# One block for both layers: the second layer's first MLP moved into the first layer's last rounds

### Which function is being tuned?

```python
def _L0_attn_a_ref(x, ...):          # x: 16 x 512 x 128; 16 heads of 64, segments of 32 rows
    ...
    def step(carry, inp):            # scanned over the 16 segments, in order
        mem, z = carry
        ...
        out = beta * mem_out + (1.0 - beta) * sdpa
        mem = mem + jnp.einsum('bhnk,bhnv->bhkv', sk, v_s - prev_v)
        z = z + sk.sum(axis=2)
        return ((mem, z), out)

def _L0_ffn_ref(x, ln_g, ln_b, attn_w, attn_b, gate_w, w1, b1, w2, b2, next_w, next_b):
    ...
    x_attn = _layernorm(x_flat, ln_g, ln_b) @ attn_w + attn_b + x_flat
    g = x_attn.reshape(MICRO_BATCHES, E, tpe, Dx)
    h = jax.nn.gelu(jnp.einsum('metd,edf->metf', g, w1) + b1[None, :, None, :], approximate=False)
    y = jnp.einsum('metf,efd->metd', h, w2) + b2[None, :, None, :]
    out = jax.nn.gelu(y @ next_w + next_b, approximate=False)
    ...

x = x + _L0_attn_a_ref(_layernorm(x), ...)
x = x + _L0_ffn_ref(_layernorm(x), ...)      # the first MLP
...                                          # causal attention with 16 heads of 8, then the MLP again
```

### What does the change do?

There is one block. The first layer's last three rounds are called from the second layer's engine programs, with points in VectorE's and TensorE's rounds at which the first MLP of batch 0 is put in: its statistics, normalization, transposes, up products, then the down and the next product behind the last output product. This MLP alone uses banks 6 and 7. VectorE fills the value tensor b_va inside the second of these rounds and the split tensor b_st behind the last one. SyncE loads batches 0 to 3 once tile 60 is stored. Tensors that the first layer has done with early (weights, rotary products, queries) lie under the second layer's b_x, MLP tensors and b_va; the others are freed after the last round. The load of batch 4 onward, the rest of the second layer and the loop of the first are as they were.

```diff
+    finals = {}
+    if True:
         def sb(name, shape, dt=F32):
-            return ctx.enter_context(nc.sbuf_tensor(name, shape, dt))
+            return ctx.enter_context(nc.sbuf_tensor(name, shape, dt, side="right"))
+
+        def sb_early(name, shape, dt=F32):
+            return early.enter_context(nc.sbuf_tensor(name, shape, dt))
 
         def sem(name):
             return ctx.enter_context(nc.semaphore(name))
 
         xres = sb("a_xres", [P, NG, D])
-        xout = sb("a_xout", [P, NG, D])
+        wq = sb_early("a_wqkv", [P, 3 * INNER])
+        rc = sb_early("a_rc", [P, 2, 2, INNER])
+        rn = sb_early("a_rn", [P, 2, INNER])
+        ex = sb_early("a_ex", [P, 2, INNER])
+        xin = sb_early("a_xin", [P, NG, D])
+        xhat = sb_early("a_xhat", [P, D])
+        xnT = sb_early("a_xnT", [P, P])
+        sq = sb_early("a_sq", [P, 2, INNER])
+        qT = sb_early("a_qT", [P, HP, P])
+        kT = sb_early("a_kT", [P, HP, BG, 2, SEG])
...
@@ -165,23 +169,21 @@
-        block = ctx.enter_context(nc.Block())
-
         def run(eng, iteration):
-            def step(i, g, s):
+            def step(i, g, s, *between):
                 def stage(ahead, do, *args):
                     t, tg, ts = i + ahead, (g + ahead) % NG, s + (g + ahead) // NG
                     if not isinstance(t, int) or 0 <= t < NT:
                         do(t, tg, ts, *args)
-                iteration(stage, i)
-            for i in range(NT - NG, NT):
-                step(i, i % NG, i // NG)
+            step(NT - NG, 0, NSEG - 1)
+            return lambda i, *between: step(i, i % NG, i // NG, *between)
...
+            def store_last(g):
                 store((NSEG - 1) * NG + g, g, NSEG - 1)
 
-            for g in range(NG):
+            def stored_last(g):
                 sp.wait_ge(s_st[g], 16 * NSEG + 16)
+                sp.wait_ge(s_v, NT)
+
+            finals["sync"] = store_last, stored_last
...
-            def iteration(stage, i):
+            def iteration(stage, i, between=None):
                 stage(3, make_xhat)
                 stage(0, add_mem, 1)
                 stage(1, transpose_p)
                 stage(0, add_x)
+                if between:
+                    between("x added")
                 stage(1, read_num)
                 stage(1, add_mem, 0)
+                if between:
+                    between("memory added")
                 stage(4, row_stats)
                 if isinstance(i, int) and i == -3:
                     dve.wait_ge(s_late, LATE_ALL)
                 stage(3, rope_products, 0)
                 stage(2, softmax_head)
+                if between:
+                    between("maximum taken")
                 stage(3, rope_products, 1)
                 stage(2, read_prev)
                 stage(2, softmax_sum)
 
             fill()
-            run(dve, iteration)
...
-            def iteration(stage, i):
+            def iteration(stage, i, between=None):
...
                 stage(2, scores)
                 stage(1, attend)
+                if between:
+                    between("attend")
...
                 stage(1, update, 1)
                 stage(1, output)
+                if between:
+                    between("output")
                 stage(2, read_num, 0)
                 stage(4, transpose_x)
                 stage(2, read_num, 1)
+                if between:
+                    between("read")
                 stage(3, transpose_key)
                 stage(4, project_q)
                 stage(2, update, 0)
+                if between:
+                    between("update")
                 stage(4, project_k)
 
-            run(pe, iteration)
+            finals["tensor"] = run(pe, iteration)
+
+        def early_read(eng):
+
+            for read in (s_tqr, s_tkr, s_sq, s_sk):
+                eng.wait_ge(read, NT)
+
+        def features_read(eng):
+            eng.wait_ge(s_tsq, NT)
+            eng.wait_ge(s_S, NT)
+
+        def previous_read(eng):
+            eng.wait_ge(s_tk, NT)
+
+        return finals, early_read, features_read, previous_read
+
 
...
-        build_attn_a(*FIRST_LAYER.pop(), begin)
-
         XS = 8
         NTI_W = 3 * BANK
+        VS = 3
+        ps = ctx.enter_context(nc.psum_tensor("ps", [P, 8, BANK], F32))
+        xout = sb("a_xout", [P, NG, D])
+        s_x = [sem(f"xin{k}") for k in range(4)]
+        block = ctx.enter_context(nc.Block())
+        held, early = ExitStack(), ExitStack()
...
+        first, early_read, features_read, previous_read = build_attn_a(*FIRST_LAYER.pop(), begin, block, ps, xout, held, early)
+        early.close()
         X = sb("b_x", [P, XS, NC, D])
...
-        block = ctx.enter_context(nc.Block())
+        def mlp_bank(b, m, j=0):
+
+            return (0 if run_of[m, b] else 6) + j % 2
 
         def flow(iteration):
             for i in range(-AHEAD, B + BEHIND):
                 def stage(ahead, do, *args):
-                    if 0 <= i + ahead < B:
-                        do(i + ahead, *args)
+                    b = i + ahead
+                    if 0 <= b < B and not (b == 0 and do.__name__.startswith("mlp_") and args[0] == 0):
+                        do(b, *args)
                 iteration(stage, i)
+
+        flows = {}
         @block.sync
         def _(sp):
...
+            store_last, stored_last = first["sync"]
+            store_last(0)
+            stored_last(0)
+            for b in range(4):
+                sp.dma_start(X[:, b], x1[b].rearrange("(c p) d -> p c d", p=P)).then_inc(s_x[b], 16)
+            for g in range(1, NG):
+                store_last(g)
+            for g in range(1, NG):
+                stored_last(g)
...
-            nc.vector.tensor_copy(cols[:], ps[:, 0, 0:NVEC]).then_inc(s_cols, 1)
-
-            def fill():
+            def fill_values():
                 for to, of in ((idb, idf), (idh, idhf), (maskb, maskf), (maskTb, maskTf)):
                     nc.vector.tensor_copy(to[:], of[:]).then_inc(s_set, 1)
-                for zero in (va, st):
-                    nc.vector.memset(zero[:], 0.0).then_inc(s_fill, 1)
-                dve.wait_ge(s_fill, 2)
-
+                features_read(dve)
+                nc.vector.memset(va[:], 0.0).then_inc(s_fill, 1)
+                dve.wait_ge(s_fill, 1)
                 nc.vector.memset(va[:, :, :, :, DB:DB + 1].rearrange("p s c h v -> p (s c h) v"), 1.0).then_inc(s_fill, 1)
+
+            def fill_splits():
+                nc.vector.memset(st[:], 0.0).then_inc(s_fill, 1)
+                dve.wait_ge(s_fill, 3)
                 for c in range(NC):
                     nc.vector.memset(st[:, c, 1, :, SROW:SROW + MROW], 1.0).then_inc(s_fill, 1)
 
@@ -1009,7 +994,7 @@
                 if n > 0:
                 dve.wait_ge(s_fo, n + 1)
-                nc.vector.tensor_tensor(pre[:], ps[:, 0, :].rearrange("p (c d) -> p c d", c=NC),
+                nc.vector.tensor_tensor(pre[:], ps[:, mlp_bank(b, m), :].rearrange("p (c d) -> p c d", c=NC),
...
@@ -1123,8 +1108,6 @@
                 stage(0, maximum, 1, 10)
                 stage(-1, gather, 3)
                 stage(2, mlp_rows, 0)
-                if i == -2:
-                    fill()
...
-            flow(iteration)
+            def beside_63(at):
+                if at == "memory added":
+                    dve.wait_ge(s_const, CONSTS)
+                    early_read(dve)
+                    nc.vector.memset(half[:], -0.5).then_inc(s_set, 1)
+                    mlp_stats(0, 0)
+                if at == "maximum taken":
+                    mlp_normal(0, 0)
+                    mlp_rows(0, 0)
+
+            def beside_64(at):
+                if at == "x added":
+                    dve.wait_ge(s_cT, 1)
+                    nc.vector.tensor_copy(cols[:], ps[:, 7, 0:NVEC]).then_inc(s_cols, 1)
+                if at == "memory added":
+                    fill_values()
+
+            first["vector"](NT - 3, beside_63)
+            first["vector"](NT - 2, beside_64)
+            first["vector"](NT - 1)
+
+            def begin_flow():
+                fill_splits()
+                mlp_bias(0, 0)
+                flow(iteration)
+
+            flows["vector"] = begin_flow
...
-            flow(iteration)
+            pool.wait_ge(s_set, 1)
+            mlp_scale(0, 0)
+            for i in range(NT - 3, NT):
+                first["gpsimd"](i)
+            mlp_add(0, 0)
+
+            flows["gpsimd"] = iteration
...
-            act.wait_ge(s_cols, 1)
 
             def mlp_keep_rows(b, m):
                 act.wait_ge(s_xlT, run_of[m, b] + 1)
-                nc.scalar.activation(xlT[:], ps[:, 0, :], ACT.Identity, bias=cols[:, C_B:C_B + 1], scale=cols[:, C_G:C_G + 1]).then_inc(s_xlTc, 1)
+                nc.scalar.activation(xlT[:], ps[:, mlp_bank(b, m), :], ACT.Identity, bias=cols[:, C_B:C_B + 1], scale=cols[:, C_G:C_G + 1]).then_inc(s_xlTc, 1)
...
-            flow(iteration)
+            act.wait_ge(s_cols, 1)
+            mlp_keep_rows(0, 0)
```

(196 more changed lines are left out.)

23 lines of the change are left out of this document (2 added, 21 removed).

### What did one profiled run look like?

One profiled execution on the slowest core, in us unless ns is written; L12 is line 12 of the kernel. 1 busy time (PEld: TensorE's weight loads), 2 busy tenths in 40 slices (PEclk: granted clock), 3 DMA queues, 4 the chain that ended last, 5 costly groups with the idle time before them and its releaser, 6 DMA issues. The chain is left out here.

```text
span 2558.0 us, 99413 instructions
## 1 busy us (share of the span) xinstructions
PE 2339.4 (91%) x44225; PEld 1488.6 (58%) x44225; DVE 1899.9 (74%) x3499; ACT 1702.1 (67%) x1973; POOL 1216.7 (48%) x984
## 2 busy tenths in 40 slices
PE   5999999989999998999999737899999999999986
PEld 3677767766667776776777614444444444444442
DVE  5777767767777776777777537788888888888871
ACT  4666566655666665666666314688888888888874
POOL 5566656656656665666666311333333333333331
PEclk8999999999999999999999867999999999999998
DMA  2000000000000000000000010001100001000000
GB/s 49 13 13 13 11 12 12 13 14 11 12 12 13 13 12 14 11 13 12 13 12 23 25 30 5 23 23 34 32 27 27 27 27 32 23 23 28 18 20 16
DMA packets 73837, 48.46 MB, mean 19 GB/s; under 512 B 8075, under 2 KB 69174, under 8 KB 73398
## 3 DMA queue, kind: packets, MB, share of 16 engines
q1 hardware_dynamic: 73398, 41.95, 5.7%
HBM read 32.77 MB, written 8.39 MB: 16 GB/s over the span
## 5 line engine op out<-in xcount | busy, mean ns | idle before, releaser
L1080 DVE TENSOR_REDUCE b_nm<-b_ps 128x2 f32<-128x1024 f32 (+2 forms) x352 | 385.5, 1120 | 73.7 <-PE b_ps L1483 72.8
L518 PE MATMUL a_ps<-a_wqkv,a_xnT 128*128 128x512 f32 x768 | 385.1, 625 | 2.5 <-issue 1.8
L1316 ACT ACTIVATE b_PT<-b_ps 128x1024 f32<-128x1024 f32 (+1 forms) x384 | 325.0, 881 | 40.1 <-PE b_ps L1504 38.7
L1200 POOL TENSOR_SCALAR_AFFINE_SELECT b_PT<-b_PT 128x768 f32<-128x768 f32 x128 | 137.9, 1077 | 382.2 <-ACT b_PT L1316 382.2
L391 POOL TENSOR_TENSOR a_rc<-a_rc,a_rn 128x1024 f32<-128x1024 f32 x128 | 304.1, 2376 | 32.8 <-DVE a_rn L295 32.8
L348 DVE TENSOR_TENSOR a_mem<-a_ps,a_mem 128x1040 f32<-128x1040 f32 x128 | 158.9, 1241 | 194.4 <-PE a_ps L596 194.4
L542 PE MATMUL a_ps<-a_mem,a_sT 64*32 64x65 f32 x16384 | 215.6, 226 | 30.2 <-issue 26.0
L542 PEld LDWEIGHTS a_ps<-a_mem,a_sT 64*32 64x32 f32 x16384 | 179.9, 106 | 63.2 <-issue 47.8
L462 ACT ACTIVATE a_kT<-a_ps 64x1024 f32<-64x1024 f32 x128 | 130.2, 1018 | 109.7 <-PE a_ps L506 109.0
L518 PEld LDWEIGHTS a_ps<-a_wqkv,a_xnT 128*128 128x128 f32 x768 | 134.1, 194 | 112.9 <-issue 100.9
L319 DVE STREAM_TRANSPOSE a_pT<-a_pn 32x512 f32<-32x512 f32 x256 | 179.3, 700 | 3.5 <-POOL a_pn L404 0.9
(11 more groups left out here) (160 smaller groups left out, 5368.5 us busy)
## 6 DMA issues: line engine op xcount, KB each, us to landing
b_w<-in_L_ffn_w_dram SPq DMA_DIRECT2D x64, 256.0 KB, 3.1
a_xin<-in_L_attn_a_x_dram SPq DMA_DIRECT2D x64, 64.0 KB
a_xres<-in_L_attn_a_x_dram SPq DMA_DIRECT2D x64, 64.0 KB
x_dram<-a_xout SPq DMA_DIRECT2D x64, 64.0 KB
b_x<-x_dram SPq DMA_DIRECT2D x16, 256.0 KB, 2.9
out_dram<-b_x SPq DMA_DIRECT2D x16, 256.0 KB, 2.5
a_wqkv<-in_L_attn_a_w_qkv_dram SPq DMA_DIRECT2D x4, 256.0 KB, 5.6
b_QT<-b_mT SPq DMA_DIRECT2D x64, 12.0 KB
```

What stands on the lines that cost most here:

```text
L518: last = nc.tensor.matmul(ps[:, b0 + j, :], xnT[:], wq[:, c:c + 512], start=True, stop=True)
L1080: nc.vector.tensor_reduce(nm[:, 0, c, h:h + 2 * np_].rearrange("p (h b) -> p b h", b=2), S, AX.X, ALU.max, negate=True).then_inc(s_Sc[half ...
L1316: nc.scalar.activation(PT[:, G % 2, h:h + 2, PT_AT[k]:PT_AT[k] + w], ps[:, b0:b0 + 2, 0:w], ACT.Exp, scale=float(DB) ** -0.5).then_inc(s_T ...
```

### How fast was the old version?

| | |
|---|---|
| time, median of 3 runs | 2555.96 us (2552.23 to 2567.09) |
| the profiled execution | 2559.7 us, span 2558.0 us, mean granted TensorE clock 0.968 |
| TensorE busy | 2339.4 us, 91% |
| VectorE busy | 1899.9 us, 74% |
| ScalarE busy | 1702.1 us, 67% |
| GpSimd busy | 1216.7 us, 48% |
| stretch 1460 to 1480 us | of 20 us: PE 9.53, VectorE 4.38, ScalarE 1.02 busy; clock 0.69 |
| stretch 1480 to 1500 us | of 20 us: PE 1.88, VectorE 12.03, ScalarE 0.78 busy; clock 0.50 |
| stretch 1500 to 1520 us | of 20 us: PE 13.20, VectorE 1.94, ScalarE 5.92 busy; clock 0.76 |

### Did it help?

The edit saved 1.5% of the run time.

| | before | after |
|---|---|---|
| time, median of 4 runs | 2558.53 us (2552.23 to 2567.09) | 2515.6 us (2513.8 to 2518.86) |
| ratio, with its 95% interval | | 0.9851 (0.9822 to 0.9881) |
| profiled execution, span | 2558.0 us | 2515.5 us |
| mean granted TensorE clock | 0.968 | 0.978 |

What follows compares the result with a forecast made beforehand. The prediction took a single chain between the two layers to bound the kernel there: 43.3 - 5.8 - 5.2 - 1.0 = 31.3 us saved. It forecast 2525 us, range 2514 to 2538.

Steps and rivals of the forecast that it cites:

- What bounds the place: Between the two layers neither engine is full; the kernel follows one chain, and all later work starts from its end.
- What is removed: From the first layer's last sum to batch 0's bias sum b_pre, 43.3 us lie on the path.
- What remains: From the start of the down products to the bias sum b_pre, 5.8 us stay on the path.
- The fill of b_va beside the last tile hides: VectorE's 5.2 us fill falls while TensorE attends the last tile, and should cost nothing.
- What the MLP adds to the last rounds: Transposes and first up product delay the last tile by 5.2 us, third and fourth up products by about 1 us.
- The sum: 43.3 us on the path less 5.8, 5.2 and 1.0 us gives 31.3 us saved, lasting to the end.
- The strongest way to the other side: Tensors' new places slow the first layer's 64 rounds; 0.7 us each costs 45 us, about 2570 us; slower: chance 0.03.

Runs made afterwards that it cites:

- one block alone: Changed kernel with batch 0's whole MLP and VectorE's fills put back behind the last round, early store and load kept; 2546.69 us, ratio 0.997 to the kernel before.

### Why was the prediction right, and which term was too large?

The main cause of the gain is the 43.3 us between the first layer's last row sum and the bias sum of batch 0's MLP, a path with hardly any other work beside it, which shrank to 4.8 us; the bias sum came 38.9 us earlier and the kernel took 2515.6 us instead of 2558.5. Put back in steps, that path measured 4.8 us in the changed kernel, 23.5 us with the MLP behind the last round, 36.9 us with VectorE's fills ahead of it too (one block alone), and 43.3 us before. So the overlap of the MLP is 18.7 us and the fills are 13.4 us. The last step is 6.4 us: 5.9 us for the block's end with store and load, and 0.5 us for up products that ran faster.

- What bounds the place: right. A single chain ran there, and all later work started from its end: the second layer's sums moved by 40.1 us at the first batch and 40.2 us at the last.
- What is removed, 43.3 us: right.
- What remains, forecast 5.8 us: measured 4.8. From the first down product to the bias sum it is 5.80 us (1470.79 to 1476.59), as forecast, but the down products start right behind the output product, 0.96 us before VectorE's row sum, from which the prediction had counted. Of the 0.96 us, 0.76 come from the fill of b_va, which holds that row sum back.
- The fill of b_va beside the last tile hides: nearly. From the last output product to the row sum it is 2.85 us with the fill there, and 2.09 us before and with the fill moved behind, so it costs 0.76 us. Moved behind the row sum it makes the path 6.8 us longer.
- What the MLP adds to the last rounds, forecast 5.2 + 1.0 us: this is the step that failed. Measured 0.1 us for the MLP and that fill together (19.63 us from the last but one output product to the last row sum, against 19.54 before, and 19.64 with the MLP behind the last round). The prediction took the MLP's durations from rows in which TensorE ran at 1.2 GHz: the first up product took 2.06 us there and 1.10 us here. It counted only part of TensorE's waits as room, and it left out what the added work does to the work around it. Before, TensorE waited in this stretch for 2.02, 1.34 and 1.33 us behind the memory read alone, and the granted clock was 0.76 and 0.73; the last tile's attention products took 1.97 + 3.31 us (timeline, before):

```profile
1462.71 1.97 PE L571 MATMUL a_ps<-a_idf,a_on 128*128 128x128 f32 x8 [1.34 <-DVE a_mem L348]
1464.61 3.31 PE L577 MATMUL a_ps<-a_pT,a_v 128*64 128x128 f32 x32
...
1469.25 0.91 PE L596 MATMUL a_ps<-a_u,a_sk 32*64 32x65 f32 x64 [1.33 <-ACT a_oT L478]
```

  With the MLP in the gaps 0.28 us of these waits is left, and 0.87 us for ScalarE's b_xaT stands in their place; the clock is 1.00, and the attention products take 1.09 + 1.97 us. The 0.1 us depends on where the count starts. From the mask product of the round before, 13 to 14 us earlier, it is 33.2 us against 32.2. Of the 1.0 us more, 0.9 lie ahead of the output product, where TensorE had no MLP work yet: the attention products of the last but one tile took 1.97 + 2.78 us there against 1.65 + 1.97 before.
- The sum: 31.3 us forecast, and 6.1 us and 1.0 us of the two terms added make 38.4 us, the measured change of the path. The time of 2515.6 us lies near the low end of the range of 2514 to 2538.
- The strongest way to the other side, a first layer slowed by the new places of its tensors: it didn't happen. From the first row sum to the last the kernel before took 1397.1 us and the changed one 1397.4 us.

How added work can cost nothing is seen against the kernel with the MLP behind the last round, whose stretch from the last but one output product to the last row sum took 19.64 us. In one kernel the MLP's products are put into that stretch, in another products of the same shapes that nobody reads. Each product is priced here from its start to the start of the next row, less the wait between them:

| share, in us | the MLP's products (changed kernel) | products that nobody reads |
|---|---|---|
| added products | +6.36 | +6.32 |
| TensorE's waits, 6.62 us without added work | -4.42 | -6.34 |
| attention products of the last tile | -2.56 | -2.56 |
| TensorE's other products there | -0.14 | +0.76 |
| row sum held back by the fill of b_va | +0.76 | +0.77 |
| sum | 0.00 | -1.05 |
| measured | -0.01 | -1.05 |

So both reasons hold: most of the work fits into waits, and what does not is paid by the clock, which went from 0.73 to 1.00 in the last 10 us. Without the faster attention products the useless work would have cost 1.5 us, by estimate from the table. The real MLP has 2.2 us of waits left, 0.87 of them for ScalarE's b_xaT, where the useless products have 0.28. The clock is no pure gain either: with the useless products the output product and the memory read ran in part at 1.2 GHz (+0.76 us in the table). That the faster attention products come from the added work, and not from chance, rests on six executions. In the three without it (before, one block alone, the MLP behind) they took 5.2 to 5.6 us. In the three with it (the changed kernel, the one with useless products, the one with the fill moved) they took about 3.1 us.

The Trainium skill, "TensorE: Matmul & The Clock Gate", section "What's actually happening", says that the clock is 1.2 GHz unless recent activity of the engine has released the gate. By that rule work in the gaps gives back time elsewhere, and the traces agree: 2.2 us in the attention products of the changed kernel.

The rest of the gain, 3.6 us of the 42.5 us between the two spans, lies behind the path. 2.3 us are TensorE's clock in the last MLP, as its up products took 6.55 us at a granted clock of 0.56 before and 3.92 us at 1.00 after. Nothing in the change touches that place, and it varies in the other kernels: three of the four took 3.92 us there too (28.2 to 28.3 us from the last sum into b_x to the end), and the one with the fill moved took 5.71 us at 0.65 (29.9 us). The other 1.2 us are between the bias sum and the first sum into b_x, a distance of 137.8 to 139.1 us in the six executions. Both are taken for scatter; what sets the moment at which the clock rises is open. The times scatter as well: in later rounds the kernel before took 2552.76 us instead of 2558.53, against which the gain would be 37 us.

### What carries over to other kernels?

Where one stage ends tile by tile and the next starts with a chain of its own, look for the earliest point at which the next stage's first input is complete, and write its chain into the last rounds; constants and fills go to an engine's gaps there. Price such work at the clock that the joined stretch will have, not at that of the idle stretch in which it stood: work put into TensorE's gaps may cost nothing, or less. A stair of kernels that puts the parts back one at a time gives each part's share from a single distance in the trace, far more sharply than the times do.

### What did the runs show of the hardware?

A large fill seems to take longer than its row says. In the changed kernel b_va (6144 elements) has a row of 5.18 us and 1.23 us of "issue" ahead of it, b_st (4096) 3.47 us and 0.81 us. Together these are 6.41 and 4.28 us, 1.04 ns for each element in both. The kernel before has the same idle ahead of the same fills (1.23 and 0.80 us). The Trainium skill, "VectorE: DVE Perf Modes", section "Zero memsets can be issued as uint32 (trn2)", says one cycle for each element whatever the type. Both sums agree with that at the 0.96 GHz that the same page gives for VectorE, in the table of its section "The TRN2 errata", while the rows alone, 0.84 to 0.85 ns, don't. Moving the fill of b_va onto the path made it 6.8 us longer, more than the row's 5.18 us.

ScalarE's table load for the first gelu, 1.28 us, stood on the path before and lies beside TensorE's memory update now (chain of waits before, then timeline after):

```profile
1505.02 1.28 ACT L1251
```

```profile
1461.12 1.28 ACT L1264 ACT_TABLE_LOAD   x1 [1.32 <-PE ps L1442]
1462.41 1.31 ACT L1264 ACTIVATE b_hT<-ps,b_cols 128x512 f32<-128x512 f32 x2
```

The Trainium skill, "ScalarE: Activation LUTs", section "What ACT_TABLE_LOAD costs", gives about 1283 ns for the load, which the trace confirms, and a drain of about 1380 ns with it, which doesn't show here: the activation starts 1.29 us after the start of the load, and ScalarE had been idle for 1.32 us ahead of it.

The first layer, whose loop has the same work in all kernels, varied more than most effects studied here: from the first row sum to the last the six profiled executions took 1385.0 to 1397.4 us. That is why the shares given here rest on distances within a trace, with one profiled execution for each kernel.
